# A four-layer graph network: the norm by halves of a layer, and the masks of graphs 2 to 7 on GpSimd

### What is the reference?

```python
h = relu(layernorm(x));  x = x + att0(h)   # logits h W a12 (h W)^T + row + column term, leaky relu, masked softmax, elu
h = relu(layernorm(x));  x = x + gru(h)    # 3 times: m = h weight[i]; aggr = A^T m; h = GRU(aggr, h)
h = relu(layernorm(x));  x = x + att2(h)   # logits (Wh a1)_i + (Wh a2)_j, masked softmax, elu
h = relu(layernorm(x));  x = x + att3(h)   # the same with a leaky relu
# mask: adj > 0;  A = (adj != 0); adj is int32 1024 x 1024 for each graph; all arithmetic float32
```

### Which lines change?

The norm's steps `mean_var`, `rstd`, `shift` work on 4 tiles, one half, at a time, and so does the wait for the output's store of the graph two before. The groups of tiles that share a bank of PSUM in `vals` and `weigh` have 2 tiles in place of 3. For graphs 2 to 7 the planner may put `mask` and `edges` on GpSimd alone; for graphs 0 and 1 it chooses as before. `vals_out` of att0 and att2 is still shared by ScalarE and VectorE at other costs. Most entries of the cost table change too, so the planner's order of all steps is a new one.

```diff
-        GROUPS = [range(3 * g, min(3 * g + 3, T)) for g in range((T + 2) // 3)]
+        GROUPS = [range(t, t + 2) for t in range(0, T, 2)]
...
-            "mask": {"DVE": 0.7, "POOL": 3.7}, "edges": {"DVE": 0.7, "POOL": 3.7},
-            "stats": {"DVE": 0.85}, "mean_var": {"DVE": 0.65}, "rstd": {"POOL": 1.95}, "shift": {"DVE": 0.17},
+            "mask": {"DVE": 0.62, "POOL": 3.7}, "edges": {"DVE": 0.62, "POOL": 3.7},
+            "stats": {"DVE": 0.8}, "mean_var": {"DVE": 0.33}, "rstd": {"POOL": 2.0}, "shift": {"DVE": 0.2},
...
-        LATENCY = {"PE": 0.25, "ACT": 0.08, "DVE": 0.08, "POOL": 0.1, "SP": 0.1}
+        LATENCY = {"PE": 0.25, "ACT": 0.15, "DVE": 0.15, "POOL": 0.15, "SP": 0.1}
...
-                step("mean_var", k, L, after=[("stats", k, L, h) for h in range(H)])
-                step("rstd", k, L, after=[("mean_var", k, L)])
-                step("shift", k, L, after=[("rstd", k, L)])
-                for t in range(0, T, 2):
-                    step("h_nat", k, L, t, after=[("shift", k, L)] + [before("store", kp, h) for h in range(H) if L == "att0"])
+                    step("mean_var", k, L, h, after=[("stats", k, L, h)])
+                    step("rstd", k, L, h, after=[("mean_var", k, L, h)])
+                    step("shift", k, L, h, after=[("rstd", k, L, h)])
+                    for t in range(h * TH, (h + 1) * TH, 2):
+                        step("h_nat", k, L, t, after=[("shift", k, L, h)] + ([before("store", kp, h)] if L == "att0" else []))
...
             def cost(name):
+                if name[0] in ("mask", "edges") and name[1] >= 2:
+                    return {"POOL": 3.7}
                 if name[0] == "gate":
                     return {"PE": 0.7 if name[4] >= 2 else 1.4}
-                if name[0] == "vals_out" and name[2] != "att3":
-                    return {"ACT": 0.48, "DVE": 0.56}
+                if name[0] == "vals_out" and name[2] == "att3":
+                    return {"DVE": 0.34}
                 return COST[name[0]]
...
+        def tiles_of(ap, h):
+            return ap[:, h * TH:(h + 1) * TH]
...
-            return bank_of(k, L, "acc", t // 3)[:, t % 3 * VW:(t % 3 + 1) * VW]
+            return bank_of(k, L, "acc", t // 2)[:, t % 2 * VW:(t % 2 + 1) * VW]
...
-            def do_shift(k, L):
-                dve.wait_ge(*made("rstd", k, L))
-                dve.scalar_tensor_tensor(shift[k][:], mean_var[k][:, :, 0], -1.0, rstd[k][:], ALU.mult, ALU.mult).then_inc(*signal("shift", k, L))
+            def do_shift(k, L, h):
+                dve.wait_ge(*made("rstd", k, L, h))
+                dve.scalar_tensor_tensor(tiles_of(shift[k], h), mean_var[k][:, h * TH:(h + 1) * TH, 0], -1.0, tiles_of(rstd[k], h),
+                                         ALU.mult, ALU.mult).then_inc(*signal("shift", k, L, h))
...
-            def do_rstd(k, L):
-                pool.wait_ge(*made("mean_var", k, L))
-                pool.tensor_scalar(rstd[k][:], mean_var[k][:, :, 1], EPS, 1.0, ALU.add, ALU.mult).then_inc(*pool_s.done("var", k, L))
+            def do_rstd(k, L, h):
+                r = tiles_of(rstd[k], h)
+                pool.wait_ge(*made("mean_var", k, L, h))
+                pool.tensor_scalar(r, mean_var[k][:, h * TH:(h + 1) * TH, 1], EPS, 1.0, ALU.add, ALU.mult).then_inc(*pool_s.done("var", k, L, h))
                 pool.wait_ge(*pool_s.last())
-                pool.tensor_tensor(rstd[k][:], rstd[k][:], minus_half[:], ALU.pow).then_inc(*signal("rstd", k, L))
+                pool.tensor_tensor(r, r, tiles_of(minus_half, h), ALU.pow).then_inc(*signal("rstd", k, L, h))
...
```

More of the change, by code:

```diff
@@ L147, in build @@
         pool_s = steps("pool_step")
-        stored = [sem(f"stored{k}") for k in SLOTS] * PAIRS
+        stored = [[sem(f"stored{k}_{h}") for h in range(H)] for k in SLOTS] * PAIRS
         setup_at = [base + edge_bytes]
@@ L192, in build @@
         COST = {
-            "load_x": {"SP": 0.7}, "load_adj": {"SP": 4.0}, "store": {"SP": 0.7},
-            "mask": {"DVE": 0.7, "POOL": 3.7}, "edges": {"DVE": 0.7, "POOL": 3.7},
-            "stats": {"DVE": 0.85}, "mean_var": {"DVE": 0.65}, "rstd": {"POOL": 1.95}, "shift": {"DVE": 0.17},
-            "h_nat": {"ACT": 0.8, "DVE": 0.5}, "turn": {"PE": 0.44}, "hT": {"ACT": 0.58, "DVE": 0.68},
-            "hT_split": {"DVE": 1.1}, "nat_split": {"DVE": 1.1}, "q": {"PE": 0.7}, "q_hi": {"ACT": 0.68}, "q_lo": {"DVE": 0.75},
@@ L198, in build @@
[L198 to L206, removed]
+            "load_x": {"SP": 0.5}, "load_adj": {"SP": 4.5}, "store": {"SP": 0.5},
@@ new lines, in build @@
+            "mask": {"DVE": 0.62, "POOL": 3.7}, "edges": {"DVE": 0.62, "POOL": 3.7},
+            "stats": {"DVE": 0.8}, "mean_var": {"DVE": 0.33}, "rstd": {"POOL": 2.0}, "shift": {"DVE": 0.2},
+            "h_nat": {"ACT": 0.8, "DVE": 0.55}, "turn": {"PE": 0.44}, "hT": {"ACT": 0.5, "DVE": 0.6},
+            "hT_split": {"DVE": 1.06}, "nat_split": {"DVE": 1.06}, "q": {"PE": 0.7}, "q_hi": {"ACT": 0.59}, "q_lo": {"DVE": 0.67},
+            "vals": {"PE": 0.45}, "vals_out": {"ACT": 0.36, "DVE": 0.34}, "s1": {"DVE": 0.42}, "own": {"PE": 0.9}, "own_out": {"ACT": 0.52, "DVE": 0.6},
@@ new lines, in build @@
+            "s2": {"PE": 1.75}, "logits": {"PE": 1.4}, "best": {"DVE": 1.26}, "less": {"DVE": 0.33}, "leaky": {"ACT": 1.06}, "probs": {"ACT": 1.05},
+            "pturn": {"PE": 0.44}, "keep": {"ACT": 0.5, "DVE": 0.61}, "weigh": {"PE": 0.9}, "mixed": {"DVE": 0.6},
+            "elu": {"ACT": 0.54}, "x": {"DVE": 1.33},
+            "gather": {"PE": 0.93}, "sum_hi": {"ACT": 0.5, "DVE": 0.6}, "sum_lo": {"DVE": 0.61},
+            "gate": {"PE": 1.4}, "gate_out": {"ACT": 0.64}, "r_n": {"DVE": 0.65}, "n_sum": {"DVE": 0.61}, "n": {"ACT": 0.68},
@@ L207, in build @@
+            "h_less_n": {"DVE": 0.61}, "z_part": {"DVE": 0.7}, "state": {"DVE": 0.66}, "state_hi": {"ACT": 0.65, "DVE": 0.45},
+            "state_lo": {"DVE": 0.61, "POOL": 1.6}, "back": {"PE": 0.44}, "nat_hi": {"ACT": 0.5, "DVE": 0.6}, "nat_lo": {"DVE": 0.6},
+            "x_gru": {"DVE": 0.6}, "setup": {"PE": 0.4}, "setup_out": {"DVE": 0.5}}
         LANDING = {"load_x": 4.0, "load_adj": 5.0, "store": 3.0}
-        LATENCY = {"PE": 0.25, "ACT": 0.08, "DVE": 0.08, "POOL": 0.1, "SP": 0.1}
+        LATENCY = {"PE": 0.25, "ACT": 0.15, "DVE": 0.15, "POOL": 0.15, "SP": 0.1}
@@ L277, in list_attention_steps @@
                     last = ("weigh", k, L, t, h - 1) if h else ("weigh", k, L, t - 1, H - 1) if t else None
-                    step("weigh", k, L, t, h, after=[("keep", k, L, t, h), ("s1", k, L), last], takes=("bank", (k, L, "acc", t // 3), 1), until=[("mixed", k, L, t // 3)])
+                    step("weigh", k, L, t, h, after=[("keep", k, L, t, h), ("s1", k, L), last], takes=("bank", (k, L, "acc", t // 2), 1), until=[("mixed", k, L, t // 2)])
             for g, r in enumerate(GROUPS):
@@ L462, in made @@
             return signals[engine_of[(what, *at)]].at(what, *at)
-        def first_pair(e, k, L):
-            return next((at[2] for what, *at in order[e] if what == "h_nat" and at[:2] == [k, L]), None)
         def signal(what, *at):
@@ L594, in weigh @@
                     pe.wait_ge(*made("s1", k, L))
-                if t % 3 == 0 and h == 0:
-                    take(k, L, "acc", t // 3)
+                if t % 2 == 0 and h == 0:
+                    take(k, L, "acc", t // 2)
                 pe.wait_ge(*made("keep", k, L, t, h))
                 for i in range(h * TH, (h + 1) * TH):
-                    m = pe.matmul(acc(k, L, t), tile_of(turned_of(k, L, t), i), vals[k][:, i, :], start=t % 3 == 0 and i == 0, stop=i == T - 1, skip_group_check=True)
+                    m = pe.matmul(acc(k, L, t), tile_of(turned_of(k, L, t), i), vals[k][:, i, :], start=t % 2 == 0 and i == 0, stop=i == T - 1, skip_group_check=True)
                 m.then_inc(*signal("weigh", k, L, t, h))
-                if h == H - 1 and t == GROUPS[t // 3][-1]:
-                    read_by(k, L, "acc", t // 3, last=("mixed", k, L, t // 3))
+                if h == H - 1 and t == GROUPS[t // 2][-1]:
+                    read_by(k, L, "acc", t // 2, last=("mixed", k, L, t // 2))
             def gather(k, l, h, c):
@@ L662, in h_nat_pair @@
             def h_nat_pair(k, L, t0):
[L663 to L666, removed]
+                act.wait_ge(*made("shift", k, L, t0 // TH))
+                if L == "att0" and k >= 2:
+                    act.wait_ge(stored[k][t0 // TH], 16 * (k // 2))
                 for t in (t0, t0 + 1):
@@ L806, in do_stats, with do_mean_var @@
                 m.then_inc(*signal("stats", k, L, h))
[L808 to L811, removed]
+            def do_mean_var(k, L, h):
+                dve.wait_ge(*made("stats", k, L, h))
+                for t in range(h * TH, (h + 1) * TH):
                     m = dve.bn_aggr(mean_var[k][:, t, :], stats[k][:, t, :])
-                m.then_inc(*signal("mean_var", k, L))
-            def do_shift(k, L):
```

(15 more changed lines are left out.)

### Where does the old version spend its time?

One profiled execution on the slowest core, in us unless ns is written; L12 is line 12 of the kernel. 1 busy time (PEld: TensorE's weight loads), 2 busy tenths in 40 slices (PEclk: granted clock), 3 DMA queues, 4 the chain that ended last, 5 costly groups with the idle time before them and its releaser, 6 DMA issues. The chain is left out here.

```text
span 1353.1 us, 22489 instructions
## 1 busy us (share of the span) xinstructions
PE 1196.3 (88%) x7732; PEld 1053.3 (78%) x7732; DVE 1021.2 (75%) x2583; ACT 792.3 (59%) x1104; POOL 318.7 (24%) x148
## 2 busy tenths in 40 slices
PE   2899989898998979999999888999999897978677
PEld 1788877787778869988778777998778797956467
DVE  4985677877678899777678799876777798654666
ACT  0666565574456767775456667765456677733346
POOL 5920012601011188000110189200110072001000
PEclk9899989998999989999999898999999998989788
DMA  8100300100320010000203010000030000000000
GB/s 270 43 1 1 125 1 1 32 1 1 124 97 29 1 32 16 17 1 1 95 30 126 1 32 16 18 1 1 6 120 1 1 9 25 17 0 1 1 1 16
DMA packets 30222, 44.51 MB, mean 33 GB/s; under 512 B 3360, under 2 KB 21920, under 8 KB 30112
## 3 DMA queue, kind: packets, MB, share of 16 engines
q1 hardware_dynamic: 27984, 42.54, 8.8%
q10 hardware_dynamic: 2128, 0.53, 0.2%
HBM read 38.87 MB, written 4.19 MB: 32 GB/s over the span
## 5 line engine op out<-in xcount | busy, mean ns | idle before, releaser
L599 PE MATMUL psum<-vals,turned 128*128 128x129 f32 x3072 | 407.2, 278 | 8.0 <-DVE turned L897 6.0
L599 PEld LDWEIGHTS psum<-vals,turned 128*128 128x128 f32 x3072 | 380.3, 194 | 17.4 <-DVE turned L897 7.9
L588 PE MATMUL psum<-ident,scores 128*128 128x128 f32 x1536 | 234.3, 286 | 58.3 <-ACT scores L701 51.9
L879 DVE CUSTOM_DVE_ANT_0 scores<-psum,mask 128x1024 f32<-128x1024 f32 x192 | 233.7, 1219 | 40.4 <-PE psum L588 18.6
L588 PEld LDWEIGHTS psum<-ident,scores 128*128 128x128 f32 x1536 | 190.8, 148 | 70.9 <-ACT scores L701 46.5
L701 ACT ACTIVATE scores<-scores,shift_by 128x1024 f32<-128x1024 f32 x192 | 216.5, 1143 | 32.9 <-DVE shift_by L889 25.8
L707 ACT ACTIVATE turned<-psum 128x512 f32<-128x512 f32 x248 | 144.7, 593 | 105.1 <-PE psum L588 103.7
L694 ACT ACTIVATE scores<-scores,s_col 128x1024 f32<-128x1024 f32 x128 | 146.2, 1146 | 66.7 <-DVE vals L865 31.7
L999 POOL TENSOR_SCALAR rstd<-mean_var 128x8 f32<-128x8 f32 x32 | 7.3, 228 | 666.0 <-DVE mean_var L812 624.7
L616 PE MATMUL psum<-edges,part_hi 128*128 128x512 f32 x384 | 154.6, 403 | 0.3 <-ACT extra L673 0.3
L616 PE MATMUL psum<-edges,part_lo 128*128 128x512 f32 x384 | 152.1, 396 | 0.0
(11 more groups left out here) (140 smaller groups left out, 2049.6 us busy)
## 6 DMA issues: line engine op xcount, KB each, us to landing
adj_in<-in_adj SPq DMA_DIRECT2D x32, 1024.0 KB, 9.1
xs<-in_x SPq DMA_DIRECT2D x16, 256.0 KB, 2.9
out_x<-h_nat SPq DMA_DIRECT2D x16, 256.0 KB, 2.8
raw_w_ih<-in_L_gnn_w_ih ACTq DMA_DIRECT2D x1, 192.0 KB, 4.5
raw_w_hh<-in_L_gnn_w_hh SPq DMA_DIRECT2D x1, 192.0 KB, 4.7
raw_weight<-in_L_gnn_weight SPq DMA_DIRECT2D x1, 192.0 KB, 5.0
raw_W<-in_L_gnn_W ACTq DMA_DIRECT2D x1, 64.0 KB, 2.9
raw_a<-in_L_gnn_a ACTq DMA_DIRECT2D x1, 64.0 KB, 3.3
```

The lines of the kernel that those rows point to most:

```text
L588: m = pe.transpose(tile_of(to, i), tile_of(scores_of(k, L, t), h * TH + i), ident[:])
L599: m = pe.matmul(acc(k, L, t), tile_of(turned_of(k, L, t), i), vals[k][:, i, :], start=t % 3 == 0 and i == 0, stop=i == T - 1, skip_group_c ...
L879: dve.tensor_tensor_reduce(scores_of(k, L, t), logit.rearrange("p b n -> p (b n)"), mask[k][:, t, :], 1.0, LOWEST, ALU.add, ALU.max, top[k ...
```

### What were the times without the change?

| | |
|---|---|
| time, median of 3 | 1357.48 us |
| the profiled execution | 1354.85 us, span 1353.1 us |
| TensorE (PE) | busy 1196.3 us, 88% |
| VectorE (DVE) | busy 1021.2 us, 75% |
| ScalarE (ACT) | busy 792.3 us, 59% |
| GpSimd (POOL) | busy 318.7 us, 24% |
| mean granted clock of TensorE | 0.957 |
| masks and edges on GpSimd | 34 and 28, 125.4 and 107.8 us |
| `rstd` on GpSimd (L1001) | 32 of 1668 ns |
| `shift` on VectorE (L817) | 32 of 288 ns |
| TensorE busy from 0 to 40 and from 40 to 80 us | 12.78 and 34.87 us |
| GpSimd busy from 0 to 40 and from 40 to 80 us | 24.45 and 30.90 us |

### What was expected?

TensorE was taken to bound the kernel, busy 1196.3 of 1353.1 us. The terms -19 (norm), -8 (masks), -5 (clock) and +10 (GpSimd's costs) summed to -22 us, about 1336 us, range 1305 to 1366.

### What happened to the run time?

The edit saved 3.4% of the run time.

The changed kernel takes 1310.7 us (median, 1309.9 to 1313.26) against 1356.97 us (1356.23 to 1357.85) for the kernel before on the same chips: 46.3 us less, a ratio of 0.9662 (95% interval 0.9645 to 0.9679). The profiled execution has a span of 1311.4 us, 41.7 us shorter than before.

A forecast was written before the change was run, and what follows sets the result against it.

The forecast's parts named there:

- TensorE bounds the kernel, and its waits before the transposes are the prize: TensorE, busy 1196.3 of 1353.1 us; largest waits before transposes of the scores, 51.9 us, and of h, 25.0 and 13.8 us.
- the idle time set aside for the first 80 us: Setup and loads: about 45 us of TensorE's idle time, which the change was said to hardly touch.
- VectorE loses about 40 us of masks, worth 8 us: Masks and edges of graphs 2 to 7: about 40 us leave VectorE, which feeds the exponentials; claimed -8 us.
- GpSimd beside it, and norm steps queued behind masks, cost 10 us: GpSimd work slows VectorE beside it, and norm steps queue behind masks of 3.7 us; charged +10 us.
- Half of the 38.8 us of norm waits goes, 19 us: Before the transposes of h: the first half's norm chain starts earlier and hides behind the second; claimed about -19 us.
- Shorter gaps keep TensorE's clock up, 5 us: On TensorE: shorter idle gaps keep it at its higher granted clock (mean 0.957); claimed -5 us.
- GpSimd's order could hold up the graphs, 1375 us: GpSimd's in-order masks and edges delay norms and neighbour sums; with the norm's gain lost, about 1375 us; slower given 0.21.

### Why the direction was right and the size half of what came

The outcome: 1310.7 against 1356.97 us, 46.3 us faster. The main cause, by TensorE's time, is that it stopped running out of work where the two graphs in flight changed layers: its waits for the exponentials of the scores fell from 51.9 to 21.6 us, by 30.3 us. The norm's waits fell by 11.8 us, others rose, and its idle time fell by 34.1 us in all; the other 7.6 of the 41.7 us between the two profiled spans are less busy time for the same matmuls. In the kernel before, graph 3's last weighted sum began at 802.86 us, graph 4's next layer started beside it, and TensorE then stood 8.63 us; after the change graph 4 starts its layer at 763.16 to 773.44 us while graph 3's last weighted sums run until 782.7 us, and no gap over 2.1 us for the scores is left between 340 and 1100 us.

These gaps come from the order of work, not from the number of masks on VectorE. With the changed kernel's order held and 48 masks and edges put back on VectorE, no such gap returned (longest score wait 2.1 us in the same stretch). With every part of the change in place and only a constant of the planner, the head start, moved from 130 to 125, a gap of 7.26 us was back in each of three pairs of graphs.

Point by point:

- "TensorE bounds the kernel, and its waits before the transposes are the prize": right. But the idle time set aside for the first 80 us, about 45 us, is misread: TensorE is busy 12.78 + 34.87 us there, so 32.4 us are idle.
- "VectorE loses about 40 us of masks, worth 8 us, since it is seldom last in the chain; GpSimd beside it, and norm steps queued behind masks, cost 10 us": together +2 us for moving the masks, and this is the first step that failed. With the changed kernel's order held and as many masks and edges on VectorE as before the change (69 against 66), the kernel took 1324.5 us: the move is worth 13.8 us with its side effects included, for 23.5 us of VectorE's busy time. The prediction read VectorE's worth from its 75% busy share over the whole span. The slowing by GpSimd is real but already inside the 13.8 us: with GpSimd 169.5 us less busy, VectorE's other work was 11 us shorter. That norm steps suffered from queueing behind masks does not show: VectorE's idle time before `shift` was 18.1 us for 64 steps against 16.5 us for 32.
- The new order of work was put at nothing: the sum has no term for the new cost table or the planner's new order, and the largest wait, the one for the exponentials, was to shrink only through VectorE's load. This is the second step that failed. The head start of 125 alone cost 11.8 us (1322.51 us); 135 cost 2.3 us (1313.04 us). The new table taken out of the changed kernel cost 28 us, with layer gaps of 4.77 and 7.68 us; put alone on the kernel before, it made that 0.2% slower (1359.51 us).
- "Half of the 38.8 us of norm waits goes, 19 us": oversized. The norm waits fell by 11.8 us, and the halves put alone on the kernel before gave 9.1 us. One wait of 11.0 of the 38.8 us lies at 35.6 us, in the setup that the prediction had itself set aside; it became 9.2 us. What is shown of the mechanism is the end of the kernel, where one graph is left and nothing hides the norm: waits of 21.5 us became 13.5 us, and 13.6 us with the halves alone.
- "Shorter gaps keep TensorE's clock up, 5 us": not shown as a price. TensorE's busy time fell by 7.6 us while the mean granted clock rose from 0.957 to 0.968, but with the head start of 125 it was as short (1187.2 us) at 0.963.
- "GpSimd's order could hold up the graphs, 1375 us": did not happen; with 107 masks and edges it is 37% busy.

That 1310.7 us still lies inside the stated range, 1305 to 1366 us, is owed to the range's width and not to the sum: its term for the norm is too large, and those for the masks and the order are too small.

How the 46.3 us divide stays open in part. Three pieces have support: the masks' move, 13.8 us with the order held; layer gaps of the kind that the head start of 125 brings back, 11.8 us; and the norm by halves at the end, 8.0 us of waits, found in every order that was looked at. They add up to some 34 us if they do not overlap, which no run tests; the other 13 us or so came with the parts together and the order that the planner drew for them. Taking parts back one at a time (masks 25, halves 34.6, pairs of tiles 6.5, cost table 28 us) costs twice the gain in sum, and these are not prices, since each draws a new order; nor, for the same reason, are the 9.1 us of the halves put alone. Whether the rest is an interplay of the parts or a good draw was not settled; the runs with 125 and 135 give draws that differ by 10 us.

### What carries over to other kernels?

Do not read an engine's worth from its share of the whole span: 23.5 us of an engine that is 75% busy and seldom last were worth 13.8 us here. When two streams are interleaved to hide each other, look at whether they change phase at the same moment; a gap that returns once per pair at the same place is the sign. Where a planner draws the order, the order is a term of the forecast: undo a part with the order held, and move an idle constant once, before giving a number to any part.

### What did the runs show of the hardware?

After the gap of 8.6 us TensorE's first work ran at half clock. The kernel before, in three stretches (us, busy us of PE, PEld, DVE, ACT, POOL with instructions, then the granted clock, DMA share, GB/s):

```profile
807.40:816.05 8.65, 0.02 (x2) 0.03 (x1) 8.33 (x20) 3.37 (x4) 8.49 (x3) 0.81 0.21 61
816.05:819.70 3.65, 3.65 (x18) 3.65 (x19) 3.65 (x10) 3.35 (x5) 3.57 (x2) 0.52 0.00 0
819.70:824.00 4.30, 4.30 (x41) 4.30 (x41) 4.12 (x18) 3.01 (x4) 4.14 (x3) 1.00 0.02 6
```

The granted clock was 0.52 in the 3.65 us after the gap, the lower level of 1.2 GHz, and 1.00 behind that. Sixteen such transposes took 3.64 us after the gap, and 2.12 us in the changed kernel behind a wait of 1.02 us, at a granted clock of 1.00. So a gap like this one costs more than its length. The Trainium skill, "TensorE: Matmul & The Clock Gate", section "What's actually happening", says that the clock is halved when the array has been idle and released by activity; the trace agrees, with 0.52 and 1.00.

VectorE is slowed by GpSimd, but not for the length of GpSimd's instruction. Beside two `edges` of GpSimd (8.19 us from 802.46) a VectorE addition with both inputs in SBUF took 1.51 us at 807.10, against a median of 0.69 us for that line, and eight other VectorE instructions ran within the same 8 us. Of the 48 additions of that line, the 34 with no arithmetic of GpSimd beside them took 0.69 us at most. Copies out of PSUM (L897) were not slowed: 51 of them ran beside GpSimd and took 0.69 us at most. The Trainium skill, "SBUF — State Buffer", section "Who interferes with whom", says that a VectorE instruction with two SBUF inputs contends with a GpSimd instruction that reads SBUF, for a pair of ports under an exclusive lock. That the two contend agrees here. The section has the loser fully blocked for the whole of the other's instruction; a block for all of a GpSimd instruction of 3.6 us does not show: the longest of these additions took 1.51 us. The measurement decides.
